# Mean layers of a graph network: summing onto the turned own rows, ScalarE writing the bias, and 1/sqrt by Newton steps on VectorE

## The chip, the cores and the metric

The kernel runs on one core of one Trainium2 chip. The metric is the device time of one launch in microseconds (us). The kernel before takes 3287.86 us, the median of three runs (3284.8 to 3288.72).

## The reference, cut to what matters

There are 50000 nodes with 256 features and 25000 edges. A first layer (stage "messages" and stage A of the kernel) is not changed. Then come two mean layers, with different weights, over the same edges (`row` is the source of the edge, `col` its destination):

```python
def _gnn_layer(x, row, col, W, b, g, beta):
    neigh = x[col]
    agg = jax.ops.segment_sum(neigh, row, num_segments=n)
    deg = jax.ops.segment_sum(jnp.ones((row.shape[0],), x.dtype), row, num_segments=n)
    deg = jnp.maximum(deg, 1.0)[:, None]
    h = (x + agg / deg) @ W.T + b
    mu = jnp.mean(h, axis=-1, keepdims=True)
    var = jnp.mean(jnp.square(h - mu), axis=-1, keepdims=True)
    hn = (h - mu) * jax.lax.rsqrt(var + EPS) * g + beta
    return jax.nn.silu(hn)
...
h = jnp.maximum(_layernorm(x, axis=-1), 0.0)
x = x + _L1_gnn_ref(h, edge_index, ...)     # two such layers, then the residual
```

All arithmetic is float32. The centring (h - mu) is done ahead in the weights and the bias: their rows have their mean taken off in the setup, so the layer's product is already centred.

## The kernel before, in words

The program runs its stages one behind the other, each a block on all engines with a barrier behind it: setup (`load_and_prepare`), `messages`, `read_slots` and `crowded_tiles`, stage A (`gated_block`), `read_slots` and `crowded_tiles` again, stage B (`mean_block`, first mean layer), two short phases, and stage C (`mean_block` with `last_layer`, the second one with the residual).

In B and C the nodes lie in 196 steps (`PAIRS`), each a pair of tiles of 128 nodes: lane p of step k holds the rows 256k + 2p and 256k + 2p + 1, so one DMA moves 1 KB x 2 a lane. An earlier stage has sorted each edge into a slot of its node's tile: `row_of` says for each slot which row of the table is to be gathered, `lane_of` to which of the tile's 128 nodes it is to be added.

A step of `mean_block` before is this chain:

- SP loads the own rows `hb` (L1352); in C it also loads the residual rows `xb` (L1359); it stores the result (L1368).
- GpSimd copies two columns of `row_of` (L1386), multiplies one element as an anchor (L80), and issues two indirect gathers into `nb` (L1397).
- VectorE makes two one-hots `hot` (`one_hot`, L1499): 128 x 128, the lane number of a slot compared with `iota`.
- TensorE counts the degree (L1416, B only) and sums the gathered rows into PSUM (`aggregate`, L1418).
- VectorE raises the degree to 1 (`degree`, L1507), inverts it (L1512), and adds the own rows to the scaled sum (`mean`, L1523, into `hm`).
- TensorE turns `hm` (`turn`, L1428, four transposes), ScalarE copies the turned tile out (`ht_out`, L1476), TensorE adds the bias by a matmul of three bfloat16 parts (L1439) and the layer's product (`layer`, L1441) in `z`.
- VectorE multiplies by the gain (`by_gain`, L1533, into `u`), ScalarE sums the squares of `z` (`square`, L1468). Once in three steps ScalarE takes the square root (`root`, L1456) and VectorE inverts it (`invert`, L1542).
- VectorE scales and adds beta (`scale`, L1553), ScalarE applies SiLU (`silu`, L1486), and in C VectorE adds the residual (`residual`, L1563).

The order of each engine's work is written out by hand by `run_steps(engine, count, unroll, stages)`: in its step s an engine does the listed stages in the order of the list, each for item s - lag. So each engine works strictly through its list, and a stage that waits holds up what stands behind it on that engine. Before, VectorE's list in C is by_gain (lag 6), residual (12), one_hot (0), invert (8), mean (2), scale (10); TensorE's is aggregate (1), turn (3), layer (5); ScalarE's is ht_out (4), silu (11), root (7), square (6). The loops are unrolled by 6, and buffers are rings of 2 or 6.

Stage A (`gated_block`), unchanged, already has the form that the change brings into B and C: it turns its own rows and adds the gathered rows to the turned tile in PSUM (L1064 and L1066), and ScalarE writes the second bias into PSUM (L1170).

Of the kernel before, what the change touches and what calls it, by code (L numbers as in the profile page):

```python
# [19 lines left out]
SC = 10  # L20
# [69 lines left out]
def program(nc, x, src, dst, attr, ew1, eb1, ew2, eb2, lew, leb, w1, b1, ln_g, ln_b, w2, b2,  # L90
# [23 lines left out]
    with whole:  # L114
        def keep(name, shape, dt):
# [7 lines left out]
        bias3 = {n: keep(n + "_3", [P, D], BF16) for n in ("b1", "bb0", "bb1")}  # L123
# [3 lines left out]
                for n in ("g0", "beta0", "g1", "beta1", "b2")}  # L127
        lane_of = {side: keep(f"lane_of_{side}", [P, NT], F32) for side in ("dst", "src")}
        row_of = {side: keep(f"row_of_{side}", [P, NT], I32) for side in ("dst", "src")}
        rdeg = keep("rdeg", [P, NT], F32)  # L130
# [19 lines left out]
        with edges:  # L150
            def ek(name, shape, dt):
# [22 lines left out]
        mean_block(nc, "B", N, PAIRS, TAIL, iota, ident, ones16, eps, w_sb["wt0"], bias3["bb0"],  # L174
                   wide["g0"], wide["beta0"], lane_of["src"], row_of["src"], rdeg, h2_rows, rows[0:MR + N, :], None, y_rows, banks)
        name_rows_of_y(nc, MR, N, row_of["src"])
        crowded_tiles(nc, "C", "src", EC, crowd, iota, lane_of, row_of, rows, N, banks)
        mean_block(nc, "C", N, PAIRS, TAIL, iota, ident, ones16, eps, w_sb["wt1"], bias3["bb1"],
                   wide["g1"], wide["beta1"], lane_of["src"], row_of["src"], rdeg, y_rows, rows, x1_rows, out, banks)


def load_and_prepare(nc, dims, e, iota, ident, ones16, eps, w_sb, bias3, lng_sb, lnb_sb, wide, slots, a):
# [3 lines left out]
    with own:  # L186
# [3 lines left out]
        def sem(name):  # L190
# [3 lines left out]
        names = ("b1", "bb0", "bb1")  # L194
# [31 lines left out]
                 for n, j in (("g0", 0), ("g0", 1), ("beta0", 0), ("g1", 0), ("g1", 1), ("beta1", 0),  # L226
                              ("b2", 0), ("b2", 1))]
# [4 lines left out]
        centred_biases = [(raw[n][:, :], n) for n in ("bb0", "bb1")]  # L232
# [1048 lines left out]
def mean_block(nc, name, N, K, TAIL, iota, ident, ones16, eps, w, bias, g_wide, b_wide, lane_of, row_of, rdeg,  # L1281
               own_rows, table, residual_rows, result, banks):
# [4 lines left out]
    U = 6  # L1287
    last_layer = residual_rows is not None
    own = Phase(nc)
    with own:  # L1290
# [8 lines left out]
        hb = ring("hb", 6, [P, 512])  # L1299
        nb = ring("nb", 6, [P, 2, D])  # L1300
        rows_now = ring("rows_now", 6, [P, 2], I32)
        hot = ring("hot", 2, [P, 2, P])
        hm = ring("hm", 2, [P, 512])
        ht = ring("ht", 2, [P, 2, 2, P])
        tick = sb("tick", [P, 2])
        squares = ring("squares", 2, [P, 512])

        ss = ring("ss", 2, [P, 6])
        sd = ring("sd", 2, [P, 6])
        rs = ring("rs", 2, [P, 6])  # L1310
        u = ring("u", 6, [P, 512])
        v = ring("v", 2, [P, 512])
        y = ring("y", 6, [P, 512])
        dg = ring("dg", 2, [P, 2])
        if last_layer:
            xb = ring("xb", 6, [P, 512])
            res = ring("res", 6, [P, 512])
        agg_ps, ht_ps, z_ps, deg_ps = banks[0:2], banks[2:4], banks[4:6], banks[6:8]

        h_in = [sem(f"h_in{m}") for m in range(6)]  # L1320
        nb_in = [sem(f"nb_in{m}") for m in range(6)]
        stored = [sem(f"stored{m}") for m in range(6)]
        cleared = sem("cleared")
        rows_copied = sem("rows_copied")
        hot_made = sem("hot_made")
        agg_done = sem("agg_done")
        deg_raised = sem("deg_raised")
        rdeg_ready = sem("rdeg_ready")
        hm_ready = sem("hm_ready")
        ht_done = sem("ht_done")  # L1330
        ht_ready = sem("ht_ready")
        z_done = sem("z_done")
        ss_set = sem("ss_set")
        ss_done = sem("ss_done")
        sd_done = sem("sd_done")
        rs_done = sem("rs_done")
        u_ready = sem("u_ready")
        v_ready = sem("v_ready")
        y_ready = sem("y_ready")
        if last_layer:  # L1340
            x_in = [sem(f"x_in{m}") for m in range(6)]
            res_ready = sem("res_ready")

        with nc.Block() as block:
            @block.sync
            def _(sp):
                def load(i, c):
                    k = U * i + c
                    wait(sp, hm_ready, k - 5)
                    full = not (isinstance(k, int) and k == K - 1)  # L1350
                    lanes = P if full else TAIL
                    sp.dma_start(hb[c % 6][0:lanes, :], pair_rows(own_rows, k) if full else last_rows(own_rows, k, lanes)).then_inc(h_in[c % 6], 16)  # L1352

                def load_residual(i, c):
                    k = U * i + c
                    wait(sp, res_ready, k - 5)
                    full = not (isinstance(k, int) and k == K - 1)
                    lanes = P if full else TAIL
# [16 lines left out]
                for m in range(6):  # L1375
                    sp.wait_ge(stored[m], 16 * ((K - m + 5) // 6))
# [219 lines left out]
```

## Time and profile before

| what | before |
|---|---|
| median of three runs | 3287.86 us |
| span of the profiled execution | 3281.0 us |
| median less span | 6.9 us |
| PE busy over the span | 2882.6 us, 88% |
| PEld (weight loads) | 2288.5 us, 70% |
| DVE (VectorE) | 2596.0 us, 79% |
| ACT (ScalarE) | 2379.8 us, 73% |
| POOL (GpSimd) | 2254.3 us, 69% |
| DMA | 545.49 MB, 166 GB/s mean |
| granted TensorE clock, mean | 0.944 |

The profile shows the span of the execution, from its first instruction to its last; no time of its own is given for that execution beside it. Busy shares are means over all stages. B_... and C_... in the names are buffers of the stages B and C; stage B runs from 1821 us to 2530 us, C from there to the end. A row that begins with PE is a matmul, PEld a weight load. A float32 matmul is issued as two pieces, so the layer's 4 products show as 8 instructions in a step.

### The profile page before, as it was taken

Reading aid. Unit: us, or ns where it says so; the run is one execution under the profiler, and the core shown is the slowest. Engines: PE = TensorE matmul, PEld = TensorE weight load, DVE = VectorE, ACT = ScalarE, POOL = GpSimd, SP = SyncE. Lnnn points to the kernel's source line nnn. Section 1 sums busy time; section 2 is a strip of 40 time slices with the busy share of each in tenths; the row PEclk is TensorE's granted clock in tenths of the full one; section 3 lists DMA queues with packets and bytes.
Section 4 is the critical chain, followed back from the end, with each engine's and each line's share of the span. In section 5 each row is a group of like instructions: output and inputs, shape, how many; then the busy total and the mean of one; then the engine's idle time right before and its main releaser. Section 6 shows DMA issues by size and latency. Waiting matters only on the chain. (4 is left out here: it accounts for less than half of the span.)

```text
span 3281.0 us, 74224 instructions
## 1 busy us (share of the span) xinstructions
PE 2882.6 (88%) x15684; PEld 2288.5 (70%) x15684; DVE 2596.0 (79%) x9105; ACT 2379.8 (73%) x5401; POOL 2254.3 (69%) x3396
## 2 busy tenths in 40 slices
PE   3767666499999999999998699999996899999997
PEld 1333333288888888888887588888885777777775
DVE  4767777578888888888887488888886788889888
ACT  1434444378888888888888388888886677777777
POOL 4777777576666666666663577777774777777774
PEclk9777877699999999999999799999998999999999
DMA  3222222334444444454444366666664688888886
GB/s 89 78 84 95 92 90 90 111 118 159 158 159 162 160 158 158 158 163 160 157 157 137 117 191 193 192 192 191 192 191 134 207 251 250 250 249 255 252 247 203
DMA packets 315743, 545.49 MB, mean 166 GB/s; under 512 B 80575, under 2 KB 83560, under 8 KB 315523
## 3 DMA queue, kind: packets, MB, share of 16 engines
q1 hardware_dynamic: 233696, 438.90, 40.9%
q0 software_dynamic: 78400, 103.22, 11.7%
q10 hardware_dynamic: 3554, 2.45, 0.3%
q14 instruction: 73, 0.60, 0.1%
q8 instruction: 20, 0.33, 0.0%
HBM read 389.78 MB, written 231.70 MB: 189 GB/s over the span
## 5 line engine op out<-in xcount | busy, mean ns | idle before, releaser
L1397 POOL DMA_INDIRECT C_nb<-rows,C_rows_now x392 | 429.1, 1095 | 145.9 <-issue 138.6
L1037 POOL DMA_INDIRECT mb<-rows,rows_now x392 | 407.5, 1040 | 175.9 <-issue 175.0
L1397 POOL DMA_INDIRECT B_nb<-rows,B_rows_now x392 | 401.8, 1025 | 157.7 <-issue 157.4
L1441 PE MATMUL bank<-wt_sb,C_ht 128*128 128x256 f32 x1568 | 395.6, 382 | 0.0
L1078 PE MATMUL bank<-w_sb,ht 128*128 128x256 f32 x1568 | 394.6, 381 | 0.0
L1441 PE MATMUL bank<-wt_sb,B_ht 128*128 128x256 f32 x1568 | 392.8, 380 | 0.0
L1098 PE MATMUL bank<-w_sb,r 128*128 128x256 f32 x1568 | 371.1, 380 | 3.0 <-ACT r L1159 3.0
L1098 PEld LDWEIGHTS bank<-w_sb,r 128*128 128x128 f32 x1568 | 283.0, 190 | 33.9 <-ACT r L1159 3.5
L1441 PEld LDWEIGHTS bank<-wt_sb,C_ht 128*128 128x128 f32 x1568 | 269.3, 192 | 46.3 <-issue 0.6
L1078 PEld LDWEIGHTS bank<-w_sb,ht 128*128 128x128 f32 x1568 | 268.4, 191 | 45.9 <-issue 0.3
L1441 PEld LDWEIGHTS bank<-wt_sb,B_ht 128*128 128x128 f32 x1568 | 267.3, 190 | 45.5
L1418 PE MATMUL bank<-C_nb,C_hot 128*128 128x256 f32 x784 | 213.0, 395 | 80.9 <-DMA C_nb<-rows,C_rows_now 55.8
L1135 ACT ACTIVATE z<-bank,nm,rs 128x256 f32<-128x256 f32 x392 | 200.2, 561 | 106.7 <-DVE nm L1243 106.2
L1066 PE MATMUL bank<-hotA,mb 128*128 128x128 f32 x1568 | 272.7, 276 | 0.0
L1476 ACT ACTIVATE C_ht<-bank 128x512 f32<-128x512 f32 x196 | 117.1, 597 | 194.4 <-PE bank L1441 167.6
L516 POOL DMA_INDIRECT xg<-in_x_dram,row_now x196 | 203.7, 1039 | 73.8 <-issue 73.4
L1043 POOL DMA_INDIRECT slots_src<-entry_nowA,place_nowA x196 | 201.3, 1027 | 76.7 <-issue 58.1
L1066 PEld LDWEIGHTS bank<-hotA,mb 128*128 128x128 f32 x1568 | 238.1, 192 | 5.0
L498 POOL DMA_INDIRECT slots_dst<-entry_now_dst,place_now_dst x196 | 202.4, 1033 | 53.5 <-issue 53.2
L1418 PEld LDWEIGHTS bank<-C_nb,C_hot 128*128 128x128 f32 x784 | 139.8, 191 | 139.1 <-issue 109.1
L569 PE MATMUL bank<-hot_dst,rest 128*128 128x392 bf16 x196 | 83.9, 428 | 173.5 <-DVE picked_dst L650 173.5
L1476 ACT ACTIVATE B_ht<-bank 128x512 f32<-128x512 f32 x196 | 117.1, 598 | 161.0 <-PE bank L1441 115.3
(211 smaller groups left out, 8260.0 us busy)
## 6 DMA issues: line engine op xcount, KB each, us to landing
xb<-in_x_dram SPq DMA_DIRECT2D x195, 256.0 KB
x_rows<-x1b SPq DMA_DIRECT2D x195, 256.0 KB
rows<-h2b SPq DMA_DIRECT2D x195, 256.0 KB
B_hb<-rows SPq DMA_DIRECT2D x195, 256.0 KB
rows<-B_y SPq DMA_DIRECT2D x195, 256.0 KB
C_hb<-rows SPq DMA_DIRECT2D x195, 256.0 KB
C_xb<-x_rows SPq DMA_DIRECT2D x195, 256.0 KB, 3.6
out_dram<-C_res SPq DMA_DIRECT2D x195, 256.0 KB
```

The costliest lines, as they stand in the source:

```text
L498: pool.indirect_dma_start(out=slots, out_offset=bass.IndirectOffsetOnAxis(ap=place_now[c % 2][:, u:u + 1], axis=0), in_=entry_now[c % 2][: ...
L516: pool.indirect_dma_start(out=xg[c % 6][:, u, :], out_offset=None, in_=x, in_offset=bass.IndirectOffsetOnAxis(ap=row_now[c % 6][:, u:u + 1 ...
L1037: pool.indirect_dma_start(out=mb[c % 8][:, j, :], out_offset=None, in_=msg_rows, in_offset=bass.IndirectOffsetOnAxis(ap=rows_now[c % 8][:, ...
L1043: pool.indirect_dma_start(out=slots, out_offset=bass.IndirectOffsetOnAxis(ap=place_now[c % 4][:, 0:1], axis=0), in_=entry_now[c % 4][:, :] ...
L1066: last = pe.matmul(to, mb[c % 8][:, j, f * P:(f + 1) * P], hot[c % 2][:, j, :], start=False, stop=True)
L1078: last = pe.matmul(part, ht[c % 2][:, f, j, :], w_sb["w1"][:, f, :], start=False, stop=(f == 1))
L1098: last = pe.matmul(o_ps[c % 2][:, j * D:(j + 1) * D], r[c % 2][:, f, j, :], w_sb["w2"][:, f, :], start=False, stop=True, skip_group_check= ...
L1135: last = act.activation(to[:, j * D:(j + 1) * D], of[:, j * D:(j + 1) * D], func, bias=nm[s % 2][:, m:m + 1], scale=rs[s % 2][:, m:m + 1])
L1397: pool.indirect_dma_start(out=nb[c % 6][:, j, :], out_offset=None, in_=table, in_offset=bass.IndirectOffsetOnAxis(ap=rows_now[c % 6][:, j: ...
L1418: last = pe.matmul(agg_ps[c % 2][:, j * D:(j + 1) * D], hot[c % 2][:, j, :], nb[c % 6][:, j, :], start=True, stop=True)
L1441: last = pe.matmul(part, ht[c % 2][:, f, j, :], w[:, f, :], start=False, stop=(f == 1))
L1476: act.activation(ht[c % 2][:, :, :, :].rearrange("p f j n -> p (f j n)"), ht_ps[c % 2][:, :], ACT.Copy).then_inc(ht_ready, 1)
```

## The change

The change rewrites `mean_block`. The own rows are turned directly (four transposes) and the gathered rows are added to the turned tile in PSUM by four more products, whose one-hot is weighted: `one_hot` now compares and multiplies by `weight`, the inverted degree. The degree is counted on VectorE, in B only: a new phase `lanes_in_rows` writes `lane_of` turned into DRAM, SP loads two of its rows broadcast to all lanes (`load_lanes`), and VectorE compares them with each lane's own slot and sums (`degree`); `weigh` inverts six values at a time. The bias stays whole in float32 over all lanes (`bias_wide`), and ScalarE writes it into the PSUM bank ahead of the product (`put_bias`); banks for the turned tile and for `z` are rings of 3. `root` goes from ScalarE and a reciprocal to VectorE: a first guess by integer arithmetic on the bits, and three Newton steps. GpSimd's gathers read their indices from `row_of` directly and are written out one behind the other, without a loop. The setup splits one bias where it split three.

```diff
+def lanes_in_rows(nc, NT, ident, lane_of, lane_rows, banks):
...
+                for n, (lo, w) in enumerate(blocks):
+                    pe.matmul(banks[n][0:w, 0:P], lane_of[:, lo:lo + w], ident[:, :], is_transpose=True,
+                              start=True, stop=True).then_inc(lanes_turned, 1)
...
+                    dve.tensor_copy(turned_sb[n][0:w, :], banks[n][0:w, 0:P]).then_inc(lanes_copied, 1)
...
+                    sp.dma_start(lane_rows[lo:lo + w, :], turned_sb[n][0:w, :]).then_inc(lanes_out, 16)
...
 # mean_block, SP
+                def load_lanes(i, c):
+                    k = U * i + c
+                    wait(sp, deg_done, k - R + 3)
+                    sp.dma_start(lanes[c % R][:, :],
+                                 lane_rows[bass.ds(2 * k, 2), :].rearrange("a b -> (a b)").partition_broadcast(P)).then_inc(lanes_in[c % R], 16)
...
-                    run_steps(sp, K, U, [(0, load), (9, load_residual), (15, store)])
+                    run_steps(sp, K, U, [(0, load), (8, load_residual), (15, store)])
-                    run_steps(sp, K, U, [(0, load), (14, store)])
+                    run_steps(sp, K, U, [(0, load_lanes), (0, load), (14, store)])
...
 # GpSimd
-                run_steps(pool, K, U, [(0, copy_rows), (0, gather)])
+                for k in range(K):
+                    wait(pool, ht_done, k - R + 1)
                     for j in range(2):
                         pool.indirect_dma_start(
+                            out=nb[k % R][:, j, :], out_offset=None, in_=table,
+                            in_offset=bass.IndirectOffsetOnAxis(ap=row_of[:, 2 * k + j:2 * k + j + 1], axis=0),
...
 # TensorE
+                def turn_and_sum(i, c):
+                    k = U * i + c
                     pe.wait_ge(hot_made, k + 1)
+                    pe.wait_ge(h_in[c % R], 16 * (i + c // R + 1))
+                    pe.wait_ge(nb_in[c % R], 32 * (i + c // R + 1))
+                    wait(pe, ht_ready, k - 2)
                     for f in range(2):
                         for j in range(2):
+                            to = ht_ps[c % 3][:, (2 * f + j) * P:(2 * f + j + 1) * P]
+                            pe.matmul(to, hb[c % R][:, j * D + f * P:j * D + (f + 1) * P], ident[:, :],
+                                      is_transpose=True, start=True, stop=False)
+                            last = pe.matmul(to, nb[c % R][:, j, f * P:(f + 1) * P], hot[c % 2][:, j, :],
+                                             start=False, stop=True)
                     last.then_inc(ht_done, 1)
...
-                    wait(pe, ss_done, k - 1)
+                    pe.wait_ge(biased, k + 1)
...
-                        pe.matmul(part, ones16[:, :], bias[:, :], start=True, stop=False)
...
-                run_steps(pe, K, U, [(1, aggregate), (3, turn), (5, layer)])
+                run_steps(pe, K, U, [(1, turn_and_sum), (2, layer)])
 # ScalarE
+                def put_bias(i, c):
+                    k = U * i + c
+                    wait(act, ss_done, k - 2)
+                    act.activation(z_ps[c % 3][:, :], bias_wide[:, :], ACT.Copy).then_inc(biased, 1)
...
-                run_steps(act, K, U, [(4, ht_out), (SC + 1, silu), (7, root), (6, square)])
+                run_steps(act, K, U, [(1, ht_out), (0, put_bias), (7, silu), (2, square)])
 # VectorE
+                def degree(i, c):
...
+                        last = dve.tensor_scalar(same[2 * (c % 2) + j][:, :], lanes[c % R][:, j * P:(j + 1) * P],
+                                                 lane_of[:, bass.ds(2 * k + j, 1)], 0.0, ALU.is_equal, ALU.add,
+                                                 accum_out=deg[c // 3 % 2][:, m:m + 1])
...
+                def weigh(i, c):
...
+                    dve.reciprocal(weight[:, bass.ds(2 * (k - c % 3), n)], deg[c // 3 % 2][:, 0:n]).then_inc(weighed, 1)
...
                 def one_hot(i, c):
                     k = U * i + c
                     wait(dve, ht_done, k - 1)
...
+                        last = dve.tensor_scalar(hot[c % 2][:, j, :], iota[:, 0:P], lane_of[:, bass.ds(2 * k + j, 1)],
+                                                 weight[:, bass.ds(2 * k + j, 1)], ALU.is_equal, ALU.mult)
...
+                def root(i, c):
...
+                    dve.wait_ge(ss_done, k + 1)
+                    wait(dve, rs_done, g)
+                    dve.tensor_scalar(var[c // 3 % 2][:, :], ss[c // 3 % 2][:, :], EPS, None, ALU.add).then_inc(var_done, 1)
+                    dve.wait_ge(var_done, g + 1)
+                    dve.tensor_scalar(guess[0][:, :].bitcast(I32), var[c // 3 % 2][:, :].bitcast(I32), -0.5, MAGIC,
+                                      ALU.mult, ALU.add).then_inc(guessed, 1)
+                    dve.tensor_scalar(half_var[:, :], var[c // 3 % 2][:, :], -0.5, None, ALU.mult).then_inc(half_done, 1)
+                    wait(dve, v_ready, 3 * (g - 1))
+                    for n in range(3):
+                        dve.wait_ge(guessed, 3 * g + n + 1)
+                        dve.tensor_tensor(square_of[:, :], guess[n][:, :], guess[n][:, :], ALU.mult).then_inc(squared, 1)
+                        dve.wait_ge(squared, 3 * g + n + 1)
+                        dve.wait_ge(half_done, g + 1)
+                        dve.tensor_tensor(left[:, :], square_of[:, :], half_var[:, :], ALU.mult).then_inc(left_done, 1)
+                        dve.wait_ge(left_done, 3 * g + n + 1)
+                        better = guess[n + 1] if n < 2 else rs[c // 3 % 2]
+                        dve.scalar_tensor_tensor(out=better[:, :], in0=left[:, :], scalar=1.5, in1=guess[n][:, :],
+                                                 op0=ALU.add, op1=ALU.mult).then_inc(guessed if n < 2 else rs_done, 1)
...
-                stages = [(6, by_gain)] + ([(2, degree)] if not last_layer else [(SC + 2, residual)])
-                stages += [(0, one_hot), (8, invert)] + ([] if last_layer else [(2, invert_degree)])
-                run_steps(dve, K, U, stages + [(2, mean), (SC, scale)])
+                if last_layer:
+                    run_steps(dve, K, U, [(3, by_gain), (9, residual), (5, root), (7, scale), (0, one_hot)])
+                else:
+                    run_steps(dve, K, U, [(7, by_gain), (9, root), (11, scale), (0, degree), (1, weigh), (4, one_hot)])
```

## Rows read from the trace of the kernel before

**Rows 1.** Busy us (and instructions) of each engine in a stretch, clock, DMA share, GB/s.

```profile
core 0: us, PE busy (x) PEld busy (x) DVE busy (x) ACT busy (x) POOL busy (x), PEclk, DMA share, GB/s
1885.00:2485.00 600.00, 595.21 (x3512) 496.82 (x3511) 517.36 (x1638) 493.44 (x1231) 443.50 (x704) 1.00 0.63 192
2600.00:3230.00 630.00, 584.45 (x3092) 470.38 (x3090) 560.62 (x1432) 483.26 (x1205) 486.62 (x686) 1.00 0.81 250
```

**Rows 2.** Timeline of GpSimd in B: start us, us, what, x count [idle before <-releaser].

```profile
2205.46 1.05 POOL L1397 DMA_INDIRECT B_nb<-rows,B_rows_now  x1 [0.53 <-issue]
2206.81 1.00 POOL L1397 DMA_INDIRECT B_nb<-rows,B_rows_now  x1 [0.30 <-issue]
```

**Rows 3.** Timeline of TensorE in stage A: second product, then turn and sum.

```profile
1200.63 1.89 PE L1098 MATMUL bank<-w_sb,r 128*128 128x256 f32 x8
...
1205.08 0.27 PE L1064 MATMUL bank<-ident,h 128*128 128x128 f32 x1
...
1205.41 0.27 PE L1064 MATMUL bank<-ident,h 128*128 128x128 f32 x1
```

**Rows 4.** Groups of ScalarE: count | busy us, mean ns | idle before, releaser.

```profile
L1486 ACT ACT_TABLE_LOAD x132 | 169.4, 1283 | 2.5 <-DVE C_v L1553 0.2
...
L1170 ACT ACTIVATE bank<-b_wide 128x512 f32<-128x512 f32 x196 | 115.6, 590 | 0.0
```

**Rows 5.** Timeline of VectorE in C.

```profile
2902.68 0.69 DVE L1533 TENSOR_TENSOR C_u<-bank,g_wide 128x512 f32<-128x512 f32 x1 [0.16 <-PE bank L1441]
2903.29 0.68 DVE L1563 TENSOR_TENSOR C_res<-C_y,C_xb 128x512 f32<-128x512 f32 x1
2903.89 0.48 DVE L1499 TENSOR_SCALAR C_hot<-iota,lane_of_src 128x128 f32<-128x128 f32 x2
2904.29 0.87 DVE L1523 SCALAR_TENSOR_TENSOR C_hm<-bank,rdeg,C_hb 128x256 f32<-128x256 f32 x2
2905.07 0.87 DVE L1553 SCALAR_TENSOR_TENSOR C_v<-C_u,C_rs,beta_wide 128x256 f32<-128x256 f32 x2
```

**Rows 6.** Timeline of VectorE in `read_slots`: comparisons with an accumulator.

```profile
1808.40 0.61 DVE L392 TENSOR_SCALAR_CACHE_REDUCE below_src<-running_src,lane 128x392 f32<-128x392 f32 x1
...
1808.94 0.62 DVE L392 TENSOR_SCALAR_CACHE_REDUCE below_src<-running_src,lane 128x392 f32<-128x392 f32 x1
```

**Rows 7.** Timeline of VectorE: tiny instructions in stage A, then in B.

```profile
1203.08 0.51 DVE L1227 BATCH_NORM_AGGREGATE mv<-st 128x2 f32<-128x6 f32 x6
...
1204.30 0.19 DVE L1241 RECIPROCAL rs<-sd 128x6 f32<-128x6 f32 x1 [0.67 <-ACT sd L1128]
1204.53 0.20 DVE L1243 SCALAR_TENSOR_TENSOR nm<-mv,rs 128x6 f32<-128x6 f32 x1
...
2204.47 0.15 DVE L1512 RECIPROCAL rdeg<-B_dg 128x2 f32 x1
2204.76 0.88 DVE L1523 SCALAR_TENSOR_TENSOR B_hm<-bank,rdeg,B_hb 128x256 f32<-128x256 f32 x2
```

**Rows 8.** Timeline in B: TensorE's next item behind a layer, and the gain.

```profile
2203.05 0.19 PE L1416 MATMUL bank<-ones,B_hot 128*128 128x1 bf16 x2
...
2203.32 0.69 DVE L1533 TENSOR_TENSOR B_u<-bank,g_wide 128x512 f32<-128x512 f32 x1 [0.18 <-PE bank L1441]
```

**Rows 9.** TensorE in C: work resumed after a pause; clock in stretches behind it.

```profile
2547.50 1.10 PE L1418 MATMUL bank<-C_nb,C_hot 128*128 128x256 f32 x4 [1.99 <-issue]
...
2728.70 1.13 PE L1418 MATMUL bank<-C_nb,C_hot 128*128 128x256 f32 x4 [2.24 <-DMA C_nb<-rows,C_rows_now]
...
2730.00:2733.40 3.40, 3.40 (x12) 2.61 (x11) 0.00 (x0) 0.00 (x0) 2.44 (x5) 0.50 0.72 252
...
2544.20:2549.40 5.20, 2.84 (x16) 2.09 (x15) 2.12 (x7) 0.93 (x2) 3.92 (x7) 1.00 0.49 137
```

**Rows 10.** Behind stage B: VectorE's first instruction of the next phase; a DMA's landing.

```profile
2525.62 0.36 DVE L739 TENSOR_SCALAR later<-row_of_src 128x392 f32<-128x392 int32 x1 [3.80 <-PEq L74]
...
C_xb<-x_rows SPq DMA_DIRECT2D x195, 256.0 KB, 3.6
```

More of the change, by code:

```diff
@@ L19 @@
 NO_LANE = 512
-SC = 10
 NO_ROW = 1 << 20
@@ L1340, in mean_block, with ends_group @@
         if last_layer:
-            x_in = [sem(f"x_in{m}") for m in range(6)]
+            x_in = [sem(f"x_in{m}") for m in range(R)]
             res_ready = sem("res_ready")
+        else:
+            lanes_in = [sem(f"lanes_in{m}") for m in range(R)]
+            deg_done = sem("deg_done")
+            weighed = sem("weighed")
+        def ends_group(k, c):
+            return c % 3 == 2 or (isinstance(k, int) and k == K - 1)
         with nc.Block() as block:
@@ L1396, in gather @@
+                pool.wait_ge(cleared, R)
+                for k in range(K):
+                    wait(pool, ht_done, k - R + 1)
                     for j in range(2):
                         pool.indirect_dma_start(
[L1398 to L1400 removed]
@@ L1407, in aggregate @@
                     k = U * i + c
                     pe.wait_ge(hot_made, k + 1)
-                    pe.wait_ge(nb_in[c % 6], 32 * (i + c // 6 + 1))
-                    wait(pe, hm_ready, k - 1)
-                    if not last_layer:
-                        wait(pe, deg_raised, k - 1)
-                        halves = hot[c % 2][:, :, :].bitcast(BF16).rearrange("p j (n w) -> p j n w", w=2)
-                        for j in range(2):
-                            pe.matmul(deg_ps[c % 2][:, 2 * j:2 * j + 1], halves[:, j, :, 1], ones16[:, 0:1], start=True, stop=True)
@@ L1417, in aggregate @@
-                    for j in range(2):
-                        last = pe.matmul(agg_ps[c % 2][:, j * D:(j + 1) * D], hot[c % 2][:, j, :], nb[c % 6][:, j, :],
-                                         start=True, stop=True)
-                    last.then_inc(agg_done, 1)
-                def turn(i, c):
-                    k = U * i + c
-                    pe.wait_ge(hm_ready, k + 1)
-                    wait(pe, ht_ready, k - 1)
+                    pe.wait_ge(h_in[c % R], 16 * (i + c // R + 1))
@@ L1495, in one_hot @@
+                def weigh(i, c):
+                    k = U * i + c
+                    if not ends_group(k, c):
+                        return
+                    dve.wait_ge(deg_done, k + 3)
+                    n = 2 * (c % 3) + 2
+                    dve.reciprocal(weight[:, bass.ds(2 * (k - c % 3), n)], deg[c // 3 % 2][:, 0:n]).then_inc(weighed, 1)
                 def one_hot(i, c):
                     k = U * i + c
-                    wait(dve, agg_done, k - 1)
-                    for j in range(2):
-                        last = dve.tensor_scalar(hot[c % 2][:, j, :], iota[:, 0:P], lane_of[:, bass.ds(2 * k + j, 1)], None,
-                                                 ALU.is_equal)
@@ L1501, in one_hot @@
-                    last.then_inc(hot_made, 1)
-                def degree(i, c):
-                    k = U * i + c
-                    dve.wait_ge(agg_done, k + 1)
-                    wait(dve, rdeg_ready, k - 1)
-                    dve.tensor_scalar(dg[c % 2][:, :], deg_ps[c % 2][:, 0:4:2], 1.0, None, ALU.max).then_inc(deg_raised, 1)
-                def invert_degree(i, c):
-                    k = U * i + c
-                    dve.wait_ge(deg_raised, k + 1)
-                    dve.reciprocal(rdeg[:, bass.ds(2 * k, 2)], dg[c % 2][:, :]).then_inc(rdeg_ready, 1)
@@ L1528, in by_gain @@
+                    last.then_inc(hot_made, 1)
                 def by_gain(i, c):
```

222 lines of the change are left out of this document (116 added, 106 removed).

## Prediction, with its working

> **What bounds the kernel now.** I read the busy time by stretch first, then the timeline of single engines inside one step, then the clock. Stage B and stage C (the two mean layers) take 196 steps each; the stretch B 1885:2485 holds 3512 TensorE matmuls at 20 a step (2 for the degree, 4, 4, 2 for the bias, 8), so 175.6 steps in 600 us, 3.42 us a step; C 2600:3230 holds 3092 at 18 a step, 171.8 steps in 630 us, 3.67 us [rows 1]. In B TensorE is busy 595 of 600 us and is the bound. GpSimd is right beside it without looking busy: its gathers begin at 2205.46 and 2206.81, and with the 0.53 and 0.30 us before them and the copy and the anchor in between a step of it lasts 3.35 us [rows 2]. In C TensorE idles 46 of 630 us, behind gathers; DMA is at 0.81 of its engines, 2.97 us of work a step. VectorE (560 us in C) and ScalarE (483 us) have room [rows 1]. So the reader should not ask which engine gets lighter, but which chain of waits comes last when all of them do.
>
> **TensorE, part by part.** Gone are the bias matmuls, the degree matmuls and the 4 aggregate pieces of 256 columns; the 4 transposes stay, and 8 pieces of 128 columns come in, one pair behind each transpose. The block before (stage A) does exactly this: such a trio begins at 1205.08 and the next at 1205.41, so 0.335 us, four of them 1.34 us. The layer's 8 pieces last 1.89 us with a last one of 0.38, so seven intervals of 0.216, 1.73 us in all [rows 3]. Sum: 3.07 us a step.
>
> **GpSimd.** The copy, the anchor and their gaps go; two gathers with 0.30 us between them stay: 2 x 1.35 = 2.7 us [rows 2]. **ScalarE.** C: 483.26 / 171.8 = 2.81 us a step; two table loads in three steps go (0.86 us), and the square root; the bias write comes, 0.59 us as the one of stage A [rows 1, 4]. At most 2.55 us. **DMA.** One 64 KB load more in B, beside 0.63 of the engines [rows 1]; the load and the gathers have five steps of lead. None of the three is above 3.07.
>
> **VectorE.** Begin to begin, in C: gain 0.61, residual 0.60, two one-hots 0.40, and a pair of scalar_tensor_tensors 0.78 [rows 5]. The new step has gain, residual, one-hots (compare and multiply in one) and one pair: 2.39 us. In B the residual's place is taken by two comparisons with an accumulator: the row of 392 elements takes 0.54 begin to begin [rows 6]; less 264 elements of 0.96 to the ns that leaves about 0.27 each, so 0.61 + 0.78 + 0.40 + 0.54 = 2.33 us. Were they as fast as plain one-hots, 2.2; at the 392-row's price 2.9.
>
> To this comes, once in three steps, `root`: 12 tiny instructions of 6 elements a lane, of which nearly every one waits for the one before. From its first to the begin of `scale`, which needs its result, are 11 links (the half of the variance lies beside one). A link with one wait: the reciprocal at 1204.30 and the product at 1204.53, 0.23 us. A link that waits for two semaphores: the reciprocal at 2204.47 and the mean at 2204.76, 0.29. By the code six are of the first kind, five of the second: 6 x 0.23 + 5 x 0.29 = 2.83 us [rows 7]. Elementwise products may be quicker than a reciprocal: the small copy-like instruction lasts 0.15, which gives 11 x 0.185 = 2.0 as the lower end; 3.0 is the upper. I take 2.6, near the rows. The table loads and reciprocal it replaces were off VectorE or 0.2 us.
>
> So VectorE's own work is (3 x 2.39 + 2.6) / 3 = 3.26 us a step, and if it could run ahead that would be the answer. It can't, and that decides. `one_hot` is the last stage of VectorE's step and `by_gain` the first; `by_gain` of a tile needs its layer, which TensorE issues behind the turn of the NEXT tile, which needs that tile's one-hot. Call the end of a one-hot behind a `root` time 0. TensorE starts its turn at 0.3 (estimate: the one-hot's last 0.08 us, a semaphore, a weight load that nothing hides). Turn and layer last 3.07 and `by_gain` starts 0.27 behind them (the next TensorE item at 2203.05, the gain at 2203.32 [rows 8]). The next turn and layer follow at 3.37, and their gain at 0.3 + 3.07 + 3.07 + 0.27 = 6.71. Two short VectorE steps fit into that (2.4, then 3.64 + 2.4 = 6.04). The third step, with the root, begins at 6.71 and ends with its one-hot at 6.71 + 2.39 + 2.6 = 11.7 us in C, 6.71 + 2.33 + 2.6 = 11.64 in B. That is a period of three steps: **3.90 us a step in C, 3.88 in B**, against 3.67 and 3.42. ScalarE keeps up on this path: it copies a turned tile at about 5.8, where its layer wants it at 7.8.
>
> **The clock.** In this period TensorE works 9.21 us and stands still once, for 11.7 - 9.2 = 2.5 us, some 0.1 less in the view, which counts a matmul's end. The rows punish such a pause: behind the ones of 1.99 us and less the granted clock stayed at full speed; behind 2.24 us it was 0.50 (1.2 GHz) for 3.4 us, from 1.3 us after the work was resumed [rows 9]. Of the pauses of 2.2 to 3.6 us that began at full speed there are twenty in the trace, eighteen in the stage of the messages and two in C, and each had a fall of 3.4 or 6.8 us near its end or within 3 us behind it; of those from 1.6 to 2.0 us none had. A fall costs half of 3.4, 1.7 us of the work on this very path, so a period with one lasts 13.4 us, 4.5 us a step. The idle time of 2.4 us lies just above the bound, so I count a fall in three of four periods: 0.75 x 1.7 / 3 = 0.425 us a step.
>
> **What is around the loops.** The phase that writes the lanes as rows: a phase's end costs 3.8 us [rows 10], four DMAs of some 3.6 us land side by side, in all about 9 us. The setup drops two of three bias splits (-2 us). The drains are shorter by some 5 us for each layer, as two to three steps fewer lie between gather and store. Together 0, give or take 10.
>
> **Sum.** The profiled execution spans 3281.0 us; the median 3287.9 lies 6.9 above it and I add that. B: (3.88 - 3.42) x 196 = +90. C: (3.90 - 3.67) x 196 = +45. Clock: 0.425 x 392 = +167. Around: 0. 3281 + 302 + 6.9 = **3590 us**. With no fall of the clock 3423, with one in every period 3645.
>
> **The rivals.**
> *No fall of the clock* (the chain of the root nearer to 2.0 than to 2.6 makes the pause 1.8 to 2.2 us, below what the rows punish): with the full 2.6 the time is 3423; with 2.0 the period is 11.1 and the time 3423 - 0.6 / 3 x 392 = 3345. For it: a root shorter by 0.2 us is enough. Against: the rows of a link.
> *The chain of tiny instructions is cheap.* Six of them that don't wait for each other take 0.51 us, 0.07 begin to begin [rows 7]; at that price the root is 0.8 us, the period 9.9 us, 3.3 us a step, and the time 3288 - 0.12 x 196 - 0.37 x 196 = 3192, faster. It decides from a root of about 1.5 us down (period 10.6, the mean of 3.42 and 3.67 times three). Against: the two rows with a wait show 0.23 and 0.29. The Trainium skill ("VectorE: DVE Perf Modes", The DRAIN you can't avoid) has eight copies take the same 13.88 us with a semaphore behind each and behind the last alone: "the semaphore costs nothing extra here". By that rule this rival would be the forecast; the rows of the tiny instructions disagree, 0.23 beside 0.07.
> *Something unseen on top* (the 64 KB broadcasts or straight-line GpSimd code make gathers late, or a fall lasts 6.8 us, as six of the twenty did): above 3700.
>
> **Chances.** My forecast, falls in many or all periods, 3480 to 3700: 0.50. No fall, 3330 to 3480: 0.27. Cheap chain, 3100 to 3280: 0.16. Above 3700: 0.05; within 0.2% of before: 0.02 (0.2% is what a measurement of this kernel can tell). Range: from 3330 to 3700 it leaves out the cheap chain and the tail. Faster 0.16, same 0.02, slower 0.82.
>
> **What would show it.** In the profile after: TensorE busy near 80% in both layers, idle once in three steps for 2 to 3 us until a one-hot; VectorE idle in front of the gain; `root` from its first instruction to `scale` 2.4 to 3 us; the granted clock at 0.50 in stretches of 3.4 us inside the layers. Wrong would be: no idle time behind the one-hot (then the layers run near 3.1 to 3.3 us a step), GpSimd above 2.9 us a step, or the comparisons of B far above 0.27 us.

## The result: 3550 us, slower by 8%, and the profile after

The changed kernel takes 3550.15 us (median of 4 runs, 3547.98 to 3551.49), the kernel before 3288.29 beside it: a ratio of 1.080, with a 95% interval of 1.078 to 1.081. The forecast was 3590 us, slower, with a range of 3330 to 3700. The profiled execution spans 3549.8 us where that of before spans 3281.0.

The page of the kernel after, its head, busy times, TensorE's row and clock of the slices, the chain that ended last and two groups:

```profile
span 3549.8 us, 74723 instructions
PE 2951.8 (83%) x16086; PEld 2412.5 (68%) x16086; DVE 2634.2 (74%) x10229; ACT 2227.5 (63%) x5399; POOL 1993.8 (56%) x2608
...
PE   3767767699999999999958888888886888888886
...
PEclk9777777799999999999978988988988989989998
...
PE 14%; DVE 6%; issue 3%; DVEq 1%; POOL 0%; DMA 0%; ACT 0%; POOLq 0%; ACTq 0%
...
L1457 PE MATMUL bank<-ident,B_hb 128*128 128x128 f32 x784 | 231.0, 295 | 146.3 <-DVE B_hot L1555 137.6
L1457 PE MATMUL bank<-ident,C_hb 128*128 128x128 f32 x784 | 229.8, 293 | 136.5 <-DVE C_hot L1555 130.3
```

The slices place the loss: the last half, stages B and C, has no 9 left in TensorE's row and mostly 8 or 9 tenths in its clock. The groups name the releaser: the turn, the first thing TensorE does in a step, idled 146 and 137 us in the two stages, nearly all of it until a one-hot. The chain view covers only a quarter of the span, so I read the cause from stretches. Busy time by stretch of after (columns as in [rows 1]), B, then C:

```profile
1900.00:2500.00 600.00, 498.12 (x2774) 433.00 (x2775) 444.89 (x1854) 336.83 (x972) 280.20 (x277) 0.89 0.58 167
2800.00:3400.00 600.00, 502.29 (x2801) 434.61 (x2800) 447.99 (x1400) 339.64 (x980) 279.27 (x280) 0.90 0.67 215
```

A step now has 20 matmuls (4 turns, 8 sums, 8 of the layer), so B took 600 / 138.7 = 4.33 us a step and C 600 / 140.05 = 4.28, where [rows 1] gives 3.42 and 3.67 (before, a step had 20 in B and 18 in C). No engine is the bound: TensorE is at 83%, VectorE at 74%, ScalarE at 56%, GpSimd at 47%, and DMA's share fell. Waits of C in 2800:3400 (engine, line waited for, us in total, times, longest):

```profile
POOL C_nb L1441 <- PE bank L1459: 275.4, 140, 4.2
ACT C_squares L1501 <- DVE C_u L1563: 138.6, 140, 2.6
DVE C_u L1563 <- PE bank L1469: 131.7, 93, 2.8
PE bank L1457 <- DVE C_hot L1555: 97.7, 47, 2.1
```

This is a circle. TensorE waits for the one-hot 47 times in 140 steps, every third step, for 2.1 us; VectorE waits for TensorE's layer 2.8 us at the longest; GpSimd, for whose gathers the loop used to wait, waits itself. VectorE over one period of three steps in C (start, us, what, idle before):

```profile
3105.30 0.69 DVE L1563 TENSOR_TENSOR C_u<-bank,g_wide 128x512 f32<-128x512 f32 x1 [0.46 <-PE bank L1469]
3105.91 0.68 DVE L1608 TENSOR_TENSOR C_res<-C_y,C_xb 128x512 f32<-128x512 f32 x1
3106.51 0.17 DVE L1573 TENSOR_SCALAR C_var<-C_ss 128x6 f32<-128x6 f32 x1
...
3106.91 0.17 DVE L1581 TENSOR_TENSOR C_square_of<-C_guess 128x6 f32<-128x6 f32 x1
3107.12 0.17 DVE L1584 TENSOR_TENSOR C_left<-C_square_of,C_half_var 128x6 f32<-128x6 f32 x1
3107.32 0.17 DVE L1587 SCALAR_TENSOR_TENSOR C_guess<-C_left,C_guess 128x6 f32<-128x6 f32 x1
...
3108.52 0.17 DVE L1587 SCALAR_TENSOR_TENSOR C_rs<-C_left,C_guess 128x6 f32<-128x6 f32 x1
3108.83 0.88 DVE L1598 SCALAR_TENSOR_TENSOR C_v<-C_u,C_rs,beta_wide 128x256 f32<-128x256 f32 x2
3109.63 0.60 DVE L1555 TENSOR_SCALAR C_hot<-iota,lane_of_src,weight 128x128 f32<-128x128 f32 x2
3110.14 0.68 DVE L1563 TENSOR_TENSOR C_u<-bank,g_wide 128x512 f32<-128x512 f32 x1
...
3115.52 0.69 DVE L1563 TENSOR_TENSOR C_u<-bank,g_wide 128x512 f32<-128x512 f32 x1 [2.79 <-PE bank L1469]
```

The root takes 3106.51 to 3108.83, 2.32 us, between the residual and the scale, and the one-hot that TensorE needs comes behind all of it. TensorE over the same time:

```profile
3106.53 1.89 PE L1469 MATMUL bank<-wt_sb,C_ht 128*128 128x256 f32 x8
3110.55 0.32 PE L1457 MATMUL bank<-ident,C_hb 128*128 128x128 f32 x1 [2.13 <-DVE C_hot L1555]
...
3112.84 2.65 PE L1469 MATMUL bank<-wt_sb,C_ht 128*128 128x256 f32 x8
...
3116.65 1.89 PE L1469 MATMUL bank<-wt_sb,C_ht 128*128 128x256 f32 x8
```

It is idle for 2.13 us, and then its own work is slow: eight layer pieces last 2.65 us, later 1.89. The clock says why (by stretch, as [rows 9]):

```profile
3110.80:3114.20 3.40, 3.40 (x16) 3.13 (x15) 1.93 (x6) 1.96 (x7) 0.36 (x1) 0.52 0.16 59
...
3116.00:3119.60 3.60, 3.60 (x28) 3.35 (x26) 3.07 (x8) 2.59 (x8) 1.82 (x3) 1.00 0.78 250
```

Behind the pause the granted clock is 0.52, TensorE's lower level of 1.2 GHz, for 3.4 us, then 1.00. The stretch of B holds 37 such falls and that of C 36, with 47 pauses in each. The length of the pause doesn't tell the two kinds apart: it is 2.0 to 2.2 us with a fall behind it and without.

### The profile page after: what moved, and what is told of

Read it like the earlier page. It is cut to its first block and busy times, and to the rows that moved or that the text cites. A ratio compares the mean times of both kernels' runs of the same rounds, so it can differ in the third digit from the quotient of the medians.

```text
span 3549.8 us, 74723 instructions
## 1 busy us (share of the span) xinstructions
PE 2951.8 (83%) x16086; PEld 2412.5 (68%) x16086; DVE 2634.2 (74%) x10229; ACT 2227.5 (63%) x5399; POOL 1993.8 (56%) x2608
## 5 line engine op out<-in xcount | busy, mean ns | idle before, releaser
L1441 POOL DMA_INDIRECT B_nb<-rows,row_of_src x392 | 397.5, 1014 | 425.3 <-PE bank L1459 347.5
L1441 POOL DMA_INDIRECT C_nb<-rows,row_of_src x392 | 392.2, 1001 | 418.1 <-PE bank L1459 351.7
L1457 PE MATMUL bank<-ident,B_hb 128*128 128x128 f32 x784 | 231.0, 295 | 146.3 <-DVE B_hot L1555 137.6
L1457 PE MATMUL bank<-ident,C_hb 128*128 128x128 f32 x784 | 229.8, 293 | 136.5 <-DVE C_hot L1555 130.3
L1459 PE MATMUL bank<-B_hot,B_nb 128*128 128x128 f32 x1568 | 303.1, 296 | 0.0
L1459 PE MATMUL bank<-C_hot,C_nb 128*128 128x128 f32 x1568 | 300.5, 294 | 0.0
L1501 ACT ACTIVATE B_squares<-bank 128x256 f32<-128x256 f32 x392 | 147.0, 380 | 223.0 <-DVE B_u L1563 223.0
L1563 DVE TENSOR_TENSOR B_u<-bank,g_wide 128x512 f32<-128x512 f32 x196 | 135.2, 690 | 192.0 <-PE bank L1469 192.0
L1459 PEld LDWEIGHTS bank<-B_hot,B_nb 128*128 128x128 f32 x1568 | 265.0, 211 | 7.9 <-issue 1.0
L1459 PEld LDWEIGHTS bank<-C_hot,C_nb 128*128 128x128 f32 x1568 | 262.5, 210 | 7.5 <-issue 0.4
```

The source lines that it names most:

```text
L1441: pool.indirect_dma_start(out=nb[k % R][:, j, :], out_offset=None, in_=table, in_offset=bass.IndirectOffsetOnAxis(ap=row_of[:, 2 * k + j:2 ...
L1457: pe.matmul(to, hb[c % R][:, j * D + f * P:j * D + (f + 1) * P], ident[:, :], is_transpose=True, start=True, stop=False)
L1459: last = pe.matmul(to, nb[c % R][:, j, f * P:(f + 1) * P], hot[c % 2][:, j, :], start=False, stop=True)
L1501: last = act.activation(squares[c % 2][:, half], z_ps[c % 3][:, half], ACT.Square, scale=0.0625, accum_out=ss[c // 3 % 2][:, m:m + 1])
L1563: dve.tensor_tensor(u[c % 6][:, :], z_ps[c % 3][:, :], g_wide[:, :], ALU.mult).then_inc(u_ready, 1)
```

## The experiments

Each kernel was timed in three rounds beside the kernel before. The us of a step are a steady stretch's length divided by its steps, which are its matmuls divided by those of one step.

**1. The two parts of the loss: idle time and clock.** The first kernel gives TensorE work that needs nothing in the pause; the results of that work are not used. The second takes one Newton step out of three.

```diff
+                    if c % 3 == 1:                  # e1_fill, ahead of the wait for the one-hot
+                        for _ in range(7):
+                            pe.matmul(banks[6][:, :], ones16[:, :], zero[:, :], start=True, stop=True)
...
-                    for n in range(3):              # e2_newton2
+                    for n in range(2):             # and the semaphore counts with it
```

> The changed kernel, with seven 512-column bfloat16 matmuls into a spare bank ahead of every third turn, about 1.5 us of work inside the pause of 2.1 us in front of the one-hot; the result is not read. Theory (the pause of 2.1 us makes the clock fall and the falls lie on the path): no falls in the layers, every period 11.6 to 11.7 us, 3.88 us a step, so 3550 - (4.33 - 3.89) x 196 - (4.28 - 3.87) x 196 = 3385 us. Rival (the falls lie beside other waits and cost nothing): 3550 us at a clock of 1.00. Rival (the extra matmuls are on the path): above 3550.

> The changed kernel with two Newton steps in place of three (a less exact root). Theory: the root's chain loses three links of 0.20 us, 2.3 becomes 1.7; the period without a fall 11.65 becomes 11.05, the pause 2.1 becomes 1.5 us, and the falls end: 3.68 us a step, 3550 - (0.65 + 0.60) x 196 = 3305 us. Rival (VectorE's work in sum is what counts, the falls stay): 0.6 us in three steps, 3550 - 0.2 x 392 = 3472 us.

Measured: 3395.7 us with the filled pause (ratio 1.031, 1.030 to 1.033) and 3312.4 us with two Newton steps (1.006, 1.004 to 1.008). With the fill the layers run at 3.88 (B) and 3.84 (C) us a step, three of which are 11.63 and 11.53 us; the periods of after that have no fall last 11.66 and 11.62. So the loop of waits is as long as it was within 0.1 us, and the 154 us that have gone are the clock's: the two layers of after hold 96 falls of 3.4 us, which at 1.6 us of time each (13.30 - 11.66 in B) are 154 us. Timeline of TensorE with the fill:

```profile
3006.26 1.67 PE L1452 MATMUL bank<-C_zero,ones 128*128 128x512 bf16 x7
3008.44 0.33 PE L1460 MATMUL bank<-ident,C_hb 128*128 128x128 f32 x1 [0.51 <-DVE C_hot L1558]
```

and its stretch in C, the clock at 1.00:

```profile
2700.00:3050.00 350.00, 333.00 (x2034) 272.22 (x2033) 290.44 (x907) 220.81 (x637) 181.45 (x183) 1.00 0.75 239
```

With two Newton steps the pause is 1.4 to 1.8 us in B and 1.4 to 1.5 in C, no clock falls in the stretches (outside them one does, behind a pause of 2.01 us), and the steps are 3.66 and 3.65. From 3.88 to 3.66 and from 3.84 to 3.65 are 0.2 us a step, 0.6 a period: three links of 0.20. So each link of the root stands on the loop one to one, and one third of the Newton steps cost 238 us, 83 by its time and 154 by pushing the pause over what the clock lets pass.

**2. How long a pause the clock lets pass.** The fill again, with two matmuls instead of seven, so that a pause of 1.6 to 1.85 us is left.

```diff
-                        for _ in range(7):
+                        for _ in range(2):          # e10_fill_short
```

> The changed kernel with two idle matmuls, not seven, ahead of every third turn: 0.43 us of the pause of 2.1 are filled, 1.6 to 1.7 stay. Theory (as the rows before: pauses of 2.0 us and less were followed by no fall): no falls, the same 3396 us as with seven. Rival (the clock falls as long as TensorE pauses once in a period at all, and some falls stay): between 3420 and 3550.

Measured: 3395.7 us (1.032, 1.030 to 1.034), the same as with seven. Its timeline in B:

```profile
2303.70 0.32 PE L1460 MATMUL bank<-ident,B_hb 128*128 128x128 f32 x1 [1.84 <-DVE B_hot L1558]
...
2573.48 0.33 PE L1460 MATMUL bank<-ident,B_hb 128*128 128x128 f32 x1 [1.89 <-DVE B_hot L1558]
```

The steady stretches have no fall, behind pauses of 1.56 to 1.85 us. But near the end of B two pauses came out longer, 2.03 and then the 1.89 us of the second line, and each has a fall behind it. The clock behind the second:

```profile
2574.40:2577.70 3.30, 3.30 (x12) 2.83 (x11) 1.53 (x9) 2.13 (x7) 0.00 (x0) 0.50 0.08 31
```

In the kernel after, the pauses have a mean of 2.19 (B) and 2.08 us (C), and four in five had a fall. So in the layers of these kernels pauses of 1.86 us and less had no fall behind them, those from 1.89 to 2.23 sometimes had and sometimes hadn't, and what tells them apart isn't shown. It isn't the number of filling matmuls that matters but whether the pause stays short: with two Newton steps it is short with no filling at all, and no fall stands in the stretches either.

**3. The order on VectorE.** The one-hot ahead of the root; or the gain, and all that follows it, one step later with the order kept; or both in C.

```diff
-  C [(3, by_gain), (9, residual), (5, root), (7, scale), (0, one_hot)]
-  B [(7, by_gain), (9, root), (11, scale), (0, degree), (1, weigh), (4, one_hot)]
+  C [(3, by_gain), (9, residual), (0, one_hot), (5, root), (7, scale)]                     # e3_hot_first
+  B [(7, by_gain), (0, degree), (1, weigh), (4, one_hot), (9, root), (11, scale)]
...
+  C [(4, by_gain), (10, residual), (6, root), (8, scale), (0, one_hot)]                    # e4_gain_later
+  B [(8, by_gain), (10, root), (12, scale), (0, degree), (1, weigh), (4, one_hot)]
...
+  C [(4, by_gain), (10, residual), (0, one_hot), (6, root), (8, scale)]                    # e7_both_c
+  B as e3_hot_first
```

> The changed kernel with another order on VectorE alone: the one-hots stand ahead of root and scale. Not an instruction more or less. Theory (the order closes a loop one-hot, turn, layer, gain, and the root stands in it): TensorE starts its turn while the root runs; by hand the period is 10.2 us with a pause of 1.0 us and no falls, 3.40 us a step, 3550 - (0.93 + 0.88) x 196 = 3195 us. Rival (VectorE is simply full, or gathers and loads are late): no change, 3550 us.

> The changed kernel with gain, root, scale and residual one step later on VectorE (lags 4, 6, 8, 10 in C; 8, 10, 12 in B), the order in the step as it was. Theory: a gain has a whole step more to wait for its layer, so the loop no longer decides and VectorE's own work does: (3 x 2.5 + 2.3) / 3 = 3.28 us a step, no falls, 3550 - (1.05 + 1.00) x 196 = 3148 us, faster than before the change. Rival (the loop is not the cause): 3550 us. Rival (a bank of z is now missed, since the bias waits for the square three steps back): between 3200 and 3400.

> Both changes of order at once: one-hots ahead of the root in B and C, and in C the gain a step later as well; root still one chain. Theory: C runs at VectorE's own work, (3 x 2.51 + 2.32) / 3 = 3.28 to 3.30 us a step, B as with the one-hots first, 3.40: 3221.5 - 0.13 x 196 = 3196 us. Rival (the loop still decides in C): 3221.

Measured: 3221.5 us with the one-hot first (0.979, 0.977 to 0.980), 3216.4 with the gain later (0.977, 0.975 to 0.978), 3201.1 with both in C (0.971, 0.970 to 0.973). The first is 329 us less than after, with the same instructions on every engine: the loss is one of order. What is left of the wait for a one-hot in C (2750:3150, with the one-hot first):

```profile
PE bank L1457 <- DVE C_hot L1555: 34.1, 39, 1.0
```

It was 2.1 us each and is 0.9, and TensorE's clock in that stretch is 1.00. The steps are 3.40 (B) and 3.42 (C); I put C's down to the gain's own loop of three steps, which still holds the root, and with both changes C comes to 3.32 (3.28 to 3.30 was expected). With the gain later alone C runs at 3.30, as expected, but B at 3.54 and not at 3.28, which is why the time is 68 us above the 3148 expected. Its waits in 1900:2400 name two new ones:

```profile
ACT B_squares L1501 <- DVE B_u L1563: 97.5, 94, 2.3
...
DVE B_same L1536 <- DMA B_lanes<-lane_rows: 38.4, 38, 2.3
...
PEld bank L1469 <- ACT B_ht L1485: 34.1, 60, 0.7
```

VectorE gets ahead and meets the load of lanes, which SP issues in the very step that wants it; and ScalarE's copy of the turned tile (the last line) comes late: on ScalarE it stands right behind the square, which waits for the gain (the first line). The time lies in the range of the rival of a missed bank, but no wait for a bias is among TensorE's. Which of the two weighs more in B this kernel doesn't tell; experiment 6 bears on the load.

**4. The root itself.** Spread over two of VectorE's steps, each tiny instruction behind a large one, the one-hots ahead of the scale (the list in short, for C; scale, residual and ScalarE's SiLU come one step later, and B is changed the same way); or back on ScalarE as a Sqrt, with a reciprocal on VectorE, as in the kernel before, everything else as after.

```diff
-  C [(3, by_gain), (9, residual), (5, root), (7, scale), (0, one_hot)]
+  C [(5, first_var), (6, better 1), (3, by_gain), (5, first_guess), (6, square 2), (10, residual),
+     (5, square 0), (6, left 2), (0, one_hot half 0), (5, left 0), (6, better 2), (0, one_hot half 1),
+     (5, better 0), (8, scale half 0), (5, square 1), (8, scale half 1), (5, left 1)]     # e5_spread
...
+  act.activation(var, ss, ACT.Sqrt, bias=eps[:, 0:1], scale=1.0).then_inc(var_done, 1)    # e6_root_scalar
+  dve.reciprocal(rs, var).then_inc(rs_done, 1)
```

> The changed kernel with the root's twelve instructions spread over two steps of VectorE, one or two behind each large instruction, so that a link of the chain waits beside a gain, a one-hot or a scale; one-hots ahead of the scale; scale, residual and silu one step later. Same arithmetic. Theory (what cost was the chain's waiting, 0.20 us a link, not its work, 0.08): VectorE has 2.5 + 12 x 0.08 / 3 = 2.8 us a step, and TensorE's 3.07 decide: 3.10 us in B, 3.15 in C, 3221 - 0.30 x 196 - 0.27 x 196 = 3110 us. Rival (DMA, at 0.85 of its engines in C at 3.42 us a step, or the gathers, become the bound in C): 3.3 us there, 3140 us. Rival (the spread instructions cost 0.2 us each wherever they stand): 3220.

> The changed kernel with the square root back on ScalarE (Sqrt with its two table loads in three steps) and one reciprocal on VectorE; all else as changed. Theory (of the parts of the change the root alone made it slower): VectorE has 2.6 us a step, TensorE 3.07, ScalarE 7.0 + 2.9 = 9.9 us in three steps, 3.3 a step; no falls; 3550 - (1.03 + 0.98) x 196 = 3156 us, up to 3200 if the table loads (1.28 us) hold up a turned tile. Rival (another part, as the sum in PSUM or the bias, makes it slow): above 3400.

Measured: 3119.8 us spread (0.947, 0.946 to 0.949) and 3160.2 with the Sqrt (0.959, 0.957 to 0.960). Timeline of VectorE, spread:

```profile
2800.41 0.17 DVE L1581 TENSOR_SCALAR C_half_var<-C_var 128x6 f32<-128x6 f32 x1
2800.48 0.69 DVE L1653 TENSOR_TENSOR C_res<-C_y,C_xb 128x512 f32<-128x512 f32 x1
2801.09 0.16 DVE L1586 TENSOR_TENSOR C_square_of<-C_guess 128x6 f32<-128x6 f32 x1
2801.16 0.34 DVE L1613 TENSOR_SCALAR C_hot<-iota,lane_of_src,weight 128x128 f32<-128x128 f32 x1
2801.42 0.16 DVE L1593 TENSOR_TENSOR C_left<-C_square_of,C_half_var 128x6 f32<-128x6 f32 x1
```

The product at 2801.09 is followed by the one-hot at 2801.16: 0.07 us, where the same product in the closed chain holds the engine for 0.20. The arithmetic of the root costs under 0.1 us an instruction; the other two thirds were waiting. TensorE is then the bound in C, 3.06 us a step, and not DMA, which the rival named: its share is 0.93, but TensorE has no gap (2700:3050, first line). The Sqrt kernel gets near that by another way and meets a full ScalarE in B (1900:2400, second line, ACT):

```profile
2700.00:3050.00 350.00, 350.00 (x2288) 320.72 (x2287) 334.94 (x1147) 279.19 (x803) 234.02 (x230) 1.00 0.93 300
...
1900.00:2400.00 500.00, 491.20 (x3078) 426.91 (x3077) 408.82 (x1489) 497.01 (x1232) 308.81 (x308) 1.00 0.77 223
```

497 of 500 us: that is what the change's move of the root away from ScalarE was good for, and the spread kernel collects it. That this kernel is fast also settles a rival: of the change's parts it leaves out the root on VectorE alone, so neither the sum in PSUM nor the bias by ScalarE made the change slow.

**5. The gathers alone.** The kernel before, with only the gathers changed to take their rows directly, unrolled over all tiles.

```diff
-                    pool.tensor_copy(rows_now[c % 6][:, :], row_of[:, bass.ds(2 * k, 2)]).then_inc(rows_copied, 1)
...
-                            in_offset=bass.IndirectOffsetOnAxis(ap=rows_now[c % 6][:, j:j + 1], axis=0),
+                            in_offset=bass.IndirectOffsetOnAxis(ap=row_of[:, 2 * k + j:2 * k + j + 1], axis=0),
```

> The kernel before with one part of the change alone: GpSimd's gathers take their indices from row_of and are written out without a loop, no copy and no anchor. Theory: GpSimd, 3.35 us a step in B and 3.6 in C, falls to 2.7 in both. B stays with TensorE at 3.42 us; C, where TensorE waited for gathers (pauses of 46 us in 630), goes from 3.67 to 3.42 us a step: 3288 - 49 = 3239 us. Rival (gathers in C were late by the DMA's load, not by GpSimd): no change, 3288.

Measured: 3195.9 us (0.970, 0.969 to 0.972), 43 us below what was expected. Its stretches in B and C:

```profile
1900.00:2400.00 500.00, 500.00 (x2955) 418.16 (x2954) 429.20 (x1378) 415.88 (x1035) 294.98 (x296) 1.00 0.64 194
2700.00:3050.00 350.00, 350.00 (x1939) 300.29 (x1938) 347.92 (x900) 297.67 (x756) 240.34 (x217) 1.00 0.90 282
```

By 20 and 18 matmuls a step these are 3.38 and 3.25 us, TensorE without a gap in both. I had set TensorE's work in C at B's 3.42, though C has no degree matmuls; the mis-sized term was that. So this one part of the change is worth 98 us by itself, and the rest of it as ordered costs some 354.

**6. The load of lanes earlier.** The spread kernel, with SP's load of lanes three steps ahead of the load of tiles in B.

```diff
-                    run_steps(sp, K, U, [(0, load_lanes), (0, load), (14, store)])
+                    run_steps(sp, K, U, [(0, load_lanes), (3, load), (18, store)])
```

> The kernel with the spread root, and in B SP's own-row load three steps later and its store four steps later in its list, so that the broadcast of the lanes no longer stands behind a load that waits for a turn. Theory (B at 3.23 us a step, C at 3.06: VectorE waits 27 us in 500 for the lanes, the only wait in B that C lacks): B comes down to 3.10 us, 3120 - 0.13 x 196 = 3095 us. Rival (B's VectorE, 455 us busy in 500, is what decides): 3120 us.

The wait that it goes for, in the spread kernel (B, 1900:2400):

```profile
DVE B_same L1536 <- DMA B_lanes<-lane_rows: 27.0, 49, 1.3
```

Measured: 3087.2 us (0.938, 0.937 to 0.940), the fastest of all. B by stretch:

```profile
1900.00:2400.00 500.00, 500.00 (x3270) 458.16 (x3269) 472.02 (x2181) 397.64 (x1144) 332.59 (x327) 1.00 0.79 236
```

B's step is 500 / 163.5 = 3.06 us (3.23 before this edit), TensorE busy 500 of 500. Both layers now run at the 3.07 us of TensorE's work, so the change's parts are worth 201 us once its order is mended (98 was what the gathers were worth alone), 463 us less than as it was made.

## Why the prediction was right

The mechanism is the forecast one, and experiments 1 and 3 show it. Several of its sizes were off, and some of the closeness of the time is luck, as told at each.

**TensorE's work, 3.07 us a step.** 3.06 us in both layers where TensorE is busy without a gap (experiment 6).

**The root, 2.6 us.** 2.32, just below the 2.4 to 3 named as its sign. Every link is 0.20, whether its instruction waits for one semaphore or two; only the last, into the scale, is 0.31. The 0.23 and 0.29 of [rows 7] were rows with a reciprocal in them; the added term for a second semaphore was wrong. The rival of the cheap chain was wrong too, in this order: the Trainium skill's statement that a semaphore "costs nothing extra" ("VectorE: DVE Perf Modes", The DRAIN you can't avoid) holds for its eight large copies, and the trace disagrees for dependent instructions of 6 elements a lane, 0.20 us with the wait and 0.07 where another instruction stands between.

**VectorE's other work, 2.39 us (C).** Two per-lane scalars make a pair of one-hots 0.51 (3109.63 to 3110.14) and not 0.40: mis-sized by 0.11, as I took the plain compare's row. The whole step with its root is 3105.30 to 3110.14, 4.84 us, against 2.39 + 2.6 = 4.99. The two errors partly cancel, which is luck. The comparisons in B are 0.27 us begin to begin (1830.06 to 1830.33), as worked out.

**The loop.** The period without a fall is 11.66 (B) and 11.62 us (C) by the trace, against 11.64 and 11.70; experiment 3 shows that it is this loop (329 us go with the order alone) and experiment 1 that its links count one to one.

**The clock.** A period with a fall is 13.30 (B) and 13.21 (C), against 13.4: a fall costs 1.6 us, 1.7 was taken. Falls stood in 72 of 92 periods, 0.78, against 0.75. That the share came out is luck: it was a guess beside a bound that I had read too high. With the bound of [rows 9], between 1.99 and 2.24 us, a pause of 2.08 to 2.19 could have gone either way, and there is no such sharp bound: falls stood behind 1.89 and 1.99 us already, and pauses of 2.23 went without. The true pause was also shorter than the 2.4 forecast. So the rival of no fall was nearer than its 0.27 says: experiment 1 shows it true with three links fewer, and by the pauses of experiment 2 (an estimate: 0.4 us off 2.1 or 2.2 leaves 1.7 or 1.8) two fewer would do.

**The sum, and the terms that failed.** The step lengths in the steady stretches were right: (4.33 - 3.42) x 196 = 178 and (4.28 - 3.67) x 196 = 120 us, in all 298, against 302. A term that failed is what is around the loops, which I took at 0, give or take 10. SP's first load of own rows in B and in C, before:

```profile
1820.92 2.72 SPq L1352 DMA_DIRECT2D B_hb<-rows  x6
...
2529.61 2.72 SPq L1352 DMA_DIRECT2D C_hb<-rows  x6
```

and after:

```profile
1826.94 0.42 SPq L1401 DMA_DIRECT2D B_hb<-rows  x1
...
2694.65 2.72 SPq L1401 DMA_DIRECT2D C_hb<-rows  x6
```

B begins 6 us later. The phase that writes the lanes takes 4 of them (1822.4 to 1826.5, where I had 9); the rest is no more than scatter, as B begins at 1826.0 in the kernel of experiment 5 too, which has no such phase. B itself lasts 867.7 us, of which 196 steps of 4.326 are 847.9 (19.8 left), and lasted 708.7, of which steps of 3.417 are 669.7 (39.0 left). C lasts 855.1, and 15.5 are left by the same count (steps of 4.284), of 751.4 before 32.5 (3.668). So what the count leaves over is 19 and 17 us less than it was, where I gave the drains 5 each: the term is 6 - 36 = -30 us.

Not all of the 36 us is filling and emptying. With the fill (experiment 1) the layers are the same but for the falls; B begins at 1828.6 us, C at 2615.8, and 27.7 and 27.5 are left. So some 20 of the 36 go with the falls: they are rarer at the ends of the layers than in the stretches. The layers hold 96 (50 in B, 46 in C, behind 123 pauses of 1.9 us and more), where the stretches' rate would make 103, and these seven account for 11 of the 20; the other 9 stay open. That is a mis-sized term of the clock: it cost 154 us where 167 were forecast. The kernel with the gathers alone (experiment 5) has 34.0 and 33.4 left, so the gathers took 5 in B and nothing in C, and some 6 a layer remain for the rest of the change, near the 5 of the forecast for fewer steps between gather and store. These are estimates from counts of steps, good to a few us.

The other 7 us are the last line of the sum. In every run with both numbers on record the time lies 1.6 to 1.8 us above its own span (3551.49 and 3549.8 for the profiled execution of after); the 6.9 came of setting a median beside an execution that was itself shorter than the median one, and between the median and the span of after lie 0.3 us. Together, -4, -30 and -7, that is the 40 us by which the forecast was high. Experiment 1 splits the same 40 in another way: without falls 3423 was forecast and 3396 measured, 27 less, of which 12 are C's step (3.84 us for 3.90) and 7 the addition of 6.9; and the clock cost 154 in place of 167, 13 less.

## What to carry to other kernels

When work moves between engines, write down the loop of waits that crosses them, and look where in an engine's program order the instruction stands that another engine waits for: the same instructions gave 3550 us with the one-hot last and 3221 with it ahead of the root, and 3087 with the small chain spread between large instructions and a load issued earlier. A chain of tiny dependent instructions is priced by its links, not by its busy time or its elements. Where TensorE's pause recurs, ask first whether its length makes the clock fall, since here a pause of 2.1 us cost 1.6 us more behind it in four cases of five; and time the parts of a change one by one, as one of these was worth 98 us alone and was buried.

## What the runs showed of the hardware that I had not expected

A tiny VectorE instruction that waits for its neighbour's result costs 0.20 us begin to begin with one semaphore or with two, and 0.07 us if one large instruction stands between the two (the large one begins 0.07 us behind it). A compare-and-multiply with two per-lane scalars takes 0.26 us begin to begin over 128 columns, where the compare alone takes 0.20 ([rows 5]). The granted clock did not fall behind pauses of 1.56 to 1.85 us in the short fill, fell there behind one of 1.89, and in the kernel after fell behind some of the pauses of 1.99 to 2.23 us and not behind others; two filling matmuls in place of seven gave the same time. Two indirect gathers one behind the other begin 1.30 us apart in the kernel after, without a copy of the indices between them, so a pair is 2.6 us where 2.7 were forecast.
